# Loads, output products, a split normalisation and the front's dummy products, changed together in an attention and feed-forward kernel on eight cores

### What does this kernel compute?

```python
def _layernorm(x, axis=-1, eps=1e-05):
    m = jnp.mean(x, axis=axis, keepdims=True)
    v = jnp.var(x, axis=axis, keepdims=True)
    return (x - m) / jnp.sqrt(v + eps)
...
        q = jnp.einsum('bsd,hde->bhse', inputs, W_q) + b_q[None, :, None, :]
        k = jnp.einsum('bsd,hde->bhse', inputs, W_k) + b_k[None, :, None, :]
        v = jnp.einsum('bsd,hde->bhse', inputs, W_v) + b_v[None, :, None, :]
        scores = jnp.einsum('bhse,bhte->bhst', q, k) / math.sqrt(head_dim)
        causal = jnp.tril(jnp.ones((seq_len, seq_len), dtype=bool))
        scores = jnp.where(causal[None, None], scores, -jnp.inf)
        attn = jax.nn.softmax(scores, axis=-1)
        wv = jnp.einsum('bhst,bhte->bshe', attn, v).reshape(inputs.shape[0], seq_len, -1)
        return wv @ W_o.T + b_o
...
        gate = jnp.einsum('bsd,hd->bsh', x, wg)
        up = jnp.einsum('bsd,hd->bsh', x, wu)
        h = jax.nn.silu(gate) * up
        return jnp.einsum('bsh,dh->bsd', h, wd)
    x = L0_attn_inputs
    x = x + _layernorm(_L0_attn_ref(_layernorm(x, axis=-1), ...), axis=-1)
    x = x + _layernorm(_L0_ffn_ref(_layernorm(x, axis=-1), ...), axis=-1)
    return x
```

### Which lines change?

- The loads of the residual rows (`x1`, 512 KB), `wo` and `bo`, issued in the front before, wait for the last split part of the first half's keys and queries (`p2_done`), and come in four pieces. The two small loads of the front are one, and the copy of `valid` becomes a task of its own (`flag`).
- The host lays the inputs out so that each partition's share of a load is contiguous; the input's values are the same. The feed-forward weights come in 12 equal pieces.
- The output product: fp32 products of `wv` and `wo` become three float32r products of high and low parts; new tasks wvt_low (VectorE), wo_hi (ScalarE) and wo_lo (GpSimd).
- ln1 of the second half is done by VectorE as the first's is. The last ln4 subtracts the mean ahead of the reciprocal deviation, and adds and scales in one instruction; `x1_mean` (ScalarE) folds ln2's mean in beforehand.
- The dummy products ahead of the first transpose: 9 in bf16, 512 columns wide, become 3 of them, four in fp32 512 wide and four 256 wide, each of 32 rows on a row strip of its own.
- The table of urgencies is another one, so the tasks' order on each engine differs.

```diff
-WARM_UP = 9
+WARM_UP = 3
 WARM_BETWEEN = (1, 4)
...
             k = (X, i)
-            add(("ln1_stat", *k), "vector", 1050 if X == 0 else 1110, ("x_load", X, i), ("ln1_stat", X, 0) if i else None)
-            add(("ln1_scale", *k), "gpsimd", 930 if X else 660, ("ln1_stat", *k), ("ln1_scale", X, 0) if i else None)
-            if X:
-                add(("ln1_norm", *k), "scalar", 1000, ("ln1_scale", *k), ("ln1_norm", X, 0) if i else None)
-            else:
-                add(("ln1_norm", *k), "vector", 660, ("ln1_scale", *k), ("ln1_norm", X, 0) if i else None)
...
-    add(("x1_load", 0), "sync", 500, ("ones",), wire=2000)
-    add(("x1_load", 1), "sync", 1700, ("x1_load", 0), wire=900)
+    for n, wire in enumerate((100, 800, 800, 800)):
+        add(("late", n), "sync", 560, ("KQ_p2", 0, 1, 1), ("late", n - 1) if n else None, wire=wire)
     for n in range(len(W_PIECES)):
         add(("w_load", n), "sync", 520, ("V_out", 0), ("KQ", 0, 1), ("T", 1, 1), ("w_split", 2), ("w_load", n - 1) if n else None, W_BEHIND.get(n),
-            wire=940 if W_PIECES[n][0] < 2 else 650)
...
                     X, n = a
-                    rows = x_keys[X * KEYS + n * 2 * P:X * KEYS + (n + 1) * 2 * P]
-                    sp.dma_start(x_in[:, X, 2 * n:2 * n + 2], rows.rearrange("(t p) d -> p t d", p=P)).then_inc(x_loaded[X][n], 16)
+                    sp.dma_start(x_in[:, X, 2 * n:2 * n + 2].rearrange("p t d -> p (t d)"), x_keys[(X * 2 + n) * P:(X * 2 + n + 1) * P])\
+                      .then_inc(x_loaded[X][n], 16)
                 elif kind == "ones":
                     sp.wait_ge(minus_one_made, 1)
                     ones_rows = k_stack[TERM_ROWS:SCORE_ROWS].rearrange("p x h n -> p (x h) n")
...
-                    sp.dma_start(wp_raw[:, n], w.rearrange("(k p) n -> p k n", p=P)).then_inc(wp_loaded[n], 16)
+                    sp.dma_start(wp_raw[:, n].rearrange("p k n -> p (k n)"), w).then_inc(wp_loaded[n], 16)
                 elif kind == "small":
-                    sp.dma_start(bqk_sb[:].rearrange("p a m -> p (a m)"), bqk).then_inc(small_loaded, 16)
-                    sp.dma_start(valid[:], valid_in).then_inc(small_loaded, 16)
+                    sp.dma_start(small[:], small_in).then_inc(small_loaded, 16)
                 elif kind == "stack":
                     stack_rows(sp, *a)
                 elif kind == "shift":
...
                     sp.wait_ge(*freed("turn", X, b))
                     sp.dma_start(q_stack[TERM_ROWS:SCORE_ROWS, X, heads.start:heads.stop, :].rearrange("p h n -> p (h n)"),
                                  max_t[0:PARTS * n, ring, :]).then_inc(shift_loaded[ring], 16)
-                elif kind == "x1_load" and a[0] == 0:
-                    sp.dma_start(x1[:].rearrange("p x t d -> p (x t) d"), x_own_in.rearrange("(t p) d -> p t d", p=P))\
-                      .then_inc(x1_loaded, 16)
-                elif kind == "x1_load":
+                elif kind == "late" and a[0] == 0:
+                    sp.wait_ge(p2_done[0], 2 * DT)
                     sp.wait_ge(zeroed, 5)
-                    sp.dma_start(bo_sb[0:2 * HIGH_ROW:HIGH_ROW], bo).then_inc(late_loaded, 16)
-                    sp.dma_start(wo_sb[:], wo.rearrange("(k p) n -> p k n", p=P)).then_inc(late_loaded, 16)
-                    sp.dma_start(bv_sb[:], bv).then_inc(late_loaded, 16)
+                    sp.dma_start(bo_sb[0:2 * HIGH_ROW:HIGH_ROW], bo).then_inc(bo_loaded, 16)
+                elif kind == "late" and a[0] == 1:
+                    sp.dma_start(prod[:, 0], wo).then_inc(wo_loaded, 16)
+                elif kind == "late":
+                    X = a[0] - 2
+                    sp.dma_start(x1[:, X].rearrange("p t d -> p (t d)"), x_own_in[X * P:(X + 1) * P]).then_inc(x1_loaded[X], 16)
                 elif kind == "w_load":
-                    n, k, first, last = W_PIECES[a[0]]
-                    w, width = ((wg, HID), (wu, HID), (wd, D))[n]
+                    n, first, last = W_PIECES[a[0]]
+                    w = (wg, wu, wd)[n]
 
                     sp.wait_ge(*full("T", 1, 1))
                     sp.wait_ge(*full("KQ", 0, 1))
                     sp.wait_ge(*freed("V", 0))
                     sp.wait_ge(wp_lo, 3)
-                    sp.dma_start(w_int[:, n, k * width + first:k * width + last], w[k * P:(k + 1) * P, first:last]).then_inc(w_loaded[n], 16)
+                    sp.dma_start(w_int[:, n, first:last], w[:, first:last]).then_inc(w_loaded[n], 16)
                 elif kind == "store":
...
                               .then_inc(scales_done[at], 1)
-                    if (k, X, i) == ("ln1", 0, [1]):
-
-                        pool.wait_ge(small_loaded, 16 * 2)
-                        nc.gpsimd.tensor_copy(sums[:, 0], valid[:].broadcast_to([P, H])).then_inc(v_filled, 1)
+                elif kind == "flag":
+                    pool.wait_ge(small_loaded, 16)
+                    nc.gpsimd.tensor_copy(sums[:, 0], valid.broadcast_to([P, H])).then_inc(flag_copied, 1)
                 elif kind == "stack":
                     stack_rows(pool, *a)
...
                     nc.gpsimd.tensor_tensor(bo_ab[low], bo_sb[low], bo_ab[low].bitcast(F32), ALU.subtract).then_inc(bo_low, 1)
+                elif kind == "wo_lo":
+                    pool.wait_ge(wo_high, 1)
+                    nc.gpsimd.tensor_tensor(wo_b[:], wo_sb, wo_a[:].bitcast(F32), ALU.subtract).then_inc(wo_low, 1)
                 elif kind == "KQ_p2":
                     X, m, side = a
...
                       .then_inc(read_last["vector"], 1)
+                elif kind == "wvt_low":
+
+                    X, k = a
+                    dve.wait_ge(wv_high, X * DT + k + 1)
+                    nc.vector.scalar_tensor_tensor(wv_b[:, k], banks("wvt", X, k)[0][:, 0:ROWS_Q], bv_sb[:, k:k + 1], wv_a[:, k].bitcast(F32),
+                                                   ALU.add, ALU.subtract).then_inc(read_last["vector"], 1)
...
                     X, t = a
-                    dve.wait_ge(rstd_done["ln4", X, t], 1)
-                    ln_norm("ln4", X, t, attn[:, X, t], banks("down0", X)[t][:, 0:D]).then_inc(y_norm[X], 1)
+                    dve.wait_ge(*moments_of("ln4", X, t))
+                    nc.vector.tensor_scalar(attn[:, X, t], banks("down0", X)[t][:, 0:D], mean_rstd("ln4", X, t)[0], None, ALU.subtract)\
+                      .then_inc(y_norm[X], 1)
                 elif kind == "ln3_stat":
                     X, i = a
                     ln_stat("ln3", X, [i], [(x1[:, X, t], x1_done[X], t + 1) for t in range(QT)])
...
                     ln_stat("ln4", X, [i], [(banks("down0", X)[t][:, 0:D], down_done[X], t + 1) for t in range(QT)])
                 elif kind == "ln4_add":
                     X, t = a
-                    dve.wait_ge(scales_done["ln2", X, t], 1)
+                    dve.wait_ge(x1_shifted, t + 1)
                     dve.wait_ge(y_norm[X], t + 1)
-                    nc.vector.scalar_tensor_tensor(attn[:, X, t], attn[:, X, t], ln_scalars("ln2", X, t)["bias"], x1[:, X, t],
-                                                   ALU.add, ALU.add).then_inc(y_done[X], 1)
+                    dve.wait_ge(rstd_done["ln4", X, t], 1)
+                    nc.vector.scalar_tensor_tensor(attn[:, X, t], attn[:, X, t], mean_rstd("ln4", X, t)[1], x1[:, X, t],
+                                                   ALU.mult, ALU.add).then_inc(y_done[X], 1)
 
         @block.scalar
         def _(act):
...
                     act.wait_ge(*full("wvt", X, k))
                     if X == 1:
                         act.wait_ge(*full("attn", 0))
-                    act.wait_ge(late_loaded, 16 * 3)
-                    nc.scalar.activation(wv[:, k], banks("wvt", X, k)[0][:, 0:ROWS_Q], ACT.Identity, bias=bv_sb[:, k:k + 1])\
-                      .then_inc(read_last["scalar"], 1)
+                    nc.scalar.activation(wv_a[:, k], banks("wvt", X, k)[0][:, 0:ROWS_Q], ACT.Identity, bias=bv_sb[:, k:k + 1])\
+                      .then_inc(wv_high, 1)
+                elif kind == "wo_hi":
+                    act.wait_ge(wo_loaded, 16)
+                    nc.scalar.activation(wo_a[:], wo_sb, ACT.Copy).then_inc(wo_high, 1)
...
                     nc.scalar.activation(attn[:, X, t], x1[:, X, t], ACT.Identity, **ln_scalars("ln3", X, t)).then_inc(x3_norm[X], 1)
+                elif kind == "x1_mean":
+                    X, t = a
+                    act.wait_ge(x3_norm[X], t + 1)
+                    act.wait_ge(scales_done["ln2", X, t], 1)
+                    nc.scalar.activation(x1[:, X, t], x1[:, X, t], ACT.Identity, bias=ln_scalars("ln2", X, t)["bias"]).then_inc(x1_shifted, 1)
                 elif kind == "xt_hi":
                     X, = a
...
 
             pe.wait_ge(consts_made, 1)
             keep_busy(WARM_UP)
-            pe.wait_ge(consts_made, 5)
+            pe.wait_ge(consts_made, 4)
+            for width in (BANK, BANK // 2):
+                for n in range(P // 32):
```

(90 more changed lines are left out.)

89 lines of the change are left out of this document (35 added, 54 removed), and 37 rows, old and new, of the table URGENCY.

### Where does the old version spend its time?

One profiled execution on the slowest core, in us unless ns is written; L12 is line 12 of the kernel. 1 busy time (PEld: TensorE's weight loads), 2 busy tenths in 40 slices (PEclk: granted clock), 3 DMA queues, 4 the chain that ended last, 5 costly groups with the idle time before them and its releaser, 6 DMA issues.

```text
span 131.9 us, 3222 instructions; the slowest of 8 cores (127.3 to 131.9 us)
## 1 busy us (share of the span) xinstructions
PE 112.9 (86%) x1020; PEld 77.3 (59%) x1020; DVE 89.4 (68%) x253; ACT 82.9 (63%) x170; POOL 63.4 (48%) x169
## 2 busy tenths in 40 slices
PE   1995993099998999899999999999999799899930
PEld 0253892076594644565554656456664589899920
DVE  1796753065757999999999798680155439837873
ACT  3082798006779999995884796659968603737500
POOL 8415699415897851633262060171097124660660
PEclk9999599559999999999999999999999859999995
DMA  3859999963564875310000000000000000000022
GB/s 80 230 135 284 132 218 218 230 180 88 154 170 101 257 231 155 96 46 3 0 6 1 5 1 1 0 6 1 7 0 0 0 5 5 0 5 0 0 80 80
DMA packets 11647, 10.59 MB, mean 80 GB/s; under 512 B 1871, under 2 KB 11438, under 8 KB 11630
## 3 DMA queue, kind: packets, MB, share of 16 engines
q1 hardware_dynamic: 11246, 9.59, 29.9%
q0 software_dynamic: 384, 0.79, 2.5%
HBM read 4.99 MB, written 0.52 MB: 42 GB/s over the span
## 4 chain that ended last, share of the span: by engine, by line
PE 55%; DVE 8%; POOL 5%; issue 4%; DMA 1%; ACT 0%; DVEq 0%
PE psum L1370 13%; PE psum L1349 12%; PE psum L1262 11%; PE psum L1329 10%; PE psum L1396 4%; DVE junk L976 3%; DVE attn L920 2%; DMA q_stack<-max_t 1%; PE psum L1378 1%; PE psum L1336 1%; PE psum L1384 1%; POOL rest_k L833 1%; POOL part_k L849 1%; PE psum L1403 1%; DVE attn L1074 1%
## 5 line engine op out<-in xcount | busy, mean ns | idle before, releaser
L976 DVE CUSTOM_DVE_ANT_0 junk<-psum,mask 128x256 bf16<-128x256 f32 (+1 forms) x64 | 49.5, 818 | 11.2 <-PE psum L1329 10.3
L1140 ACT ACTIVATE probs<-psum 128x512 f32<-128x512 f32 x64 | 34.9, 613 | 9.4 <-PE psum L1349 8.2
L1329 PE MATMUL psum<-k_stack,q_stack 96*128 96x512 bf16 (+1 forms) x96 | 25.6, 355 | 7.1 <-DMA k_stack<-part_k 5.6
L1349 PE MATMUL psum<-q_stack,k_stack 99*128 99x256 bf16 (+3 forms) x192 | 22.8, 246 | 0.5 <-DMA q_stack<-max_t 0.3
L1349 PEld LDWEIGHTS psum<-q_stack,k_stack 99*128 99x128 bf16 x192 | 15.3, 97 | 8.8 <-issue 1.0
L877 POOL TENSOR_SCALAR_AFFINE_SELECT probs<-probs 128x256 f32<-128x256 f32 x24 | 9.2, 416 | 16.9 <-ACT probs L1140 14.5
L1370 PE MATMUL psum<-probs,v_all 128*32 128x256 f32 (+2 forms) x320 | 17.2, 341 | 0.0
L815 POOL TENSOR_TENSOR rstd<-moments,neg_half 128x1 f32<-128x1 f32 (+1 forms) x16 | 9.6, 599 | 15.3 <-DVE moments L912 15.3
L1329 PEld LDWEIGHTS psum<-k_stack,q_stack 96*128 96x128 bf16 x96 | 7.1, 98 | 14.1 <-issue 7.0
L1370 PEld LDWEIGHTS psum<-probs,v_all 128*32 128x32 f32 x320 | 8.9, 109 | 6.4 <-issue 2.1
L861 POOL CAST max_part<-row_max 128x4 bf16<-128x4 f32 (+2 forms) x14 | 2.6, 189 | 18.0 <-DVE row_max L976 18.0
(11 more groups left out here) (140 smaller groups left out, 218.9 us busy)
## 6 DMA issues: line engine op xcount, KB each, us to landing
k_stack<-part_k SPq DMA_DIRECT2D x24, 128.0 KB, 3.8
x_in<-in_x_keys SPq DMA_DIRECT2D x4, 256.0 KB, 5.7
q_stack<-part_q POOLq DMA_DIRECT2D x12, 64.0 KB, 4.4
w_int<-in_wg SPq DMA_DIRECT2D x4, 192.0 KB, 4.7
q_stack<-part_q SPq DMA_DIRECT2D x12, 64.0 KB, 2.0
w_int<-in_wu SPq DMA_DIRECT2D x4, 192.0 KB, 2.5
w_int<-in_wd SPq DMA_DIRECT2D x6, 128.0 KB, 3.0
x<-in_x_own SPq DMA_DIRECT2D x1, 512.0 KB, 12.8
```

Source lines behind the costliest of these rows:

```text
L976: nc.vector.tensor_tensor_reduce(out=junk[:, at % 2, 0:n], in0=scores, in1=mask[:, S - n:], scale=1.0, scalar=MASKED, op0=ALU.add, op1=ALU ...
L1140: nc.scalar.activation(prob_unit(X, g, q, hh)[:, 0:columns(X, q)], banks("st", *a)[0][:, 0:columns(X, q)], ACT.Exp, scale=HD ** -0.5)\
L1329: ins = nc.tensor.matmul(bank[half][:, 0:width], q_stack[0:TERM_ROWS, X, h, t * P:(t + 1) * P], k_stack[0:TERM_ROWS, half, h, 0:width], st ...
L1349: ins = nc.tensor.matmul(to[:, at:at + n], k_stack[0:SCORE_ROWS, j // KT, g * GROUP + h, (j % KT) * P:(j % KT + 1) * P], q_stack[0:SCORE_R ...
```

### What were the times without the change?

| what | value |
|---|---|
| time, median of 3 runs | 132.16 us (131.98 to 133.15) |
| profiled execution, slowest core (4) | span 131.9 us; the eight cores 127.3 to 131.9 us |
| busy: PE, DVE, ACT, POOL | 112.9, 89.4, 82.9, 63.4 us |
| chain that ended last | PE 55%, DVE 8%, POOL 5% of the span |
| mean granted TensorE clock, core 4 | 0.936 |

### Did it help?

The edit saved 3.9% of the run time.

The changed kernel takes 127.06 us (median of 4 runs, 126.39 to 127.79) against 132.43 us of the kernel before beside it (131.98 to 133.15): ratio 0.9606, 95% interval 0.9551 to 0.9661, so 4% or 5.4 us faster. Its profiled execution took 126.39 us, with spans of 123.3 to 124.6 us.

A forecast was written before the change was run, and what follows sets the result against it. TensorE's waits in the front, then VectorE's maxima and TensorE's products nearly without a gap, set the end. 132.2 - 3.2 (front) - 0.5 - 1.2 (output products) - 0.3 (ln4) = 127.0 us, 8 in 10 between 124.0 and 130.2.

The forecast's parts named there:

- the front: Stretch before the first score, where TensorE waits for own rows' casts and the stacks' DMA: net 3.2 us saved.
- the output products: Twelve float32r products replace four fp32 ones per half: 0.5 us saved in the first half, 1.2 in the second.
- pieces twice as large and contiguous: Load layout in the front: counted with the moved residual rows and wo toward 2 to 3 us of the 5.61.
- an earlier first score would reach the end: Behind the first score, VectorE's maxima and TensorE's products run nearly without a gap, so an earlier start should carry through.
- the queue's term: Residual rows and wo leave the queue in which the stacks travel: 2 to 3 us of TensorE's 5.61 us wait.
- a loss for the bytes that come back later: Behind the maxima's start the moved bytes compete with stacks and feed-forward weights; included in the net 3.2 us, not sized separately.
- GpSimd's wait for the flag: In the front, copying valid held GpSimd 4.01 us and TensorE 1.46 us behind it; the change takes it away.
- The clock's dip at 12 to 16 us: Drop to half clock in the front, behind the idle time; it may go too, with no size given.
- The split last normalisation: The split ln4 at the end of the kernel saves about 0.3 us.
- strongest way to a slower kernel: Row-strip dummy products don't overlap, delaying first transposes by up to 8 us: about 134 us; slower by over 1%: 0.04.

### Why was the prediction right, and which of its terms were not?

**The outcome.** The forecast was 127.0 us (124.0 to 130.2) and the kernel takes 127.06 us, 4% faster than 132.43 us beside it. The total fits better than its terms: the front was sized 1.4 us too small (3.2 us forecast, 4.58 measured), and the output products 1.25 us too large (1.7 forecast, 0.45 measured). That the two cancel is luck.

**The main cause is the late loads.** In the kernel before, 768 KB that nobody needs before the output product and the residual additions (the residual rows, `wo`, with `bo`) were issued in the front, ahead of the copies that fill the score stacks. TensorE then waited 5.2 to 6.3 us for those copies (2.3 to 2.5 us after the change), and VectorE and ScalarE behind it. With nothing but these loads put back into the front, the changed kernel takes 131.59 us: 4.5 of its 5.4 us are gone, and it can't be told from the kernel before (ratio 0.9966, 0.9928 to 1.0004). The first score falls back from 20.21 to 24.53 us (24.79 us before), and the copy that releases it takes 6.00 us to land in place of 2.52 (7.41 before), though it is issued at 17.4 to 18.0 us in all three. With the residual rows alone put back the kernel takes 130.61 us, and with these rows alone moved behind the stacks' copies in the kernel before the first score comes 2.6 us earlier (22.18 us). The prediction named this mechanism as the largest part of the front; right. It also counted on pieces twice as large and contiguous: with all loads put back the layout stays, and the first score is only 0.26 us earlier than before. That an earlier first score would reach the end was right as well: of 4.6 us at the first score, 4.5 are still there at the second half's output product (means of the cores).

**What failed in the front: the size.** The prediction allowed 2 to 3 us for the queue, added something for GpSimd and for the clock, took off a loss for the bytes that come back later, and set 3.2 us net. The loads alone move the first score by 4.3 us (24.53 to 20.21), so the queue's term was too small by 1.3 us or more. The give-back is small: core by core, the stretch from the first score to the second half's output product is 78.42 us before and 78.54 us after, although it holds a first output product that is 0.3 us shorter, so some 0.4 us are lost, to whichever part of the change. In the changed kernel the residual rows are issued at 49.55 and 51.72 us, in a stretch where the DMA share is 0.51, as it was before, and TensorE waits at most 0.3 us for the small copies of the maxima there. That such a loss can be larger the kernel before shows, with its residual rows put right ahead of one of these copies: TensorE waited 2.01 us for it.

**What failed: GpSimd's wait for the flag.** The prediction counted it as a cause, since TensorE waited 1.46 us behind it. That wait was the slowest core's; the median of the eight is 0.49 us. With the flag's copy put back ahead of the own rows' casts alone, GpSimd waits 2.16 us again, its last cast ends at 11.60 us as against 11.42 (medians), and the kernel takes 127.17 us, 0.1 us more. Behind these products stand the stacks' copies. The clock's dip at 12 to 16 us, which the prediction hoped to lose, was on the slowest core alone too.

**What was mis-sized: the output products.** The prediction gave the float32r form 0.5 us in the first half and 1.2 us in the second. By start-to-start times it saves 0.32 us (1.83 to 1.51) and 0.13 us (1.64 to 1.51) at full clock. The 3.59 us on which the second figure rested were at half clock, and only one of the eight cores of the kernel before, the slowest, was so in that stretch. With the fp32 products put back alone the kernel takes 128.33 us, 1.27 us more; that this is more than 0.45 us isn't explained by the durations, and the intervals overlap. The stretch from that product's start to the last ln4 is 0.57 us shorter (20.37 to 19.80). Most of that is something the prediction didn't name: before, TensorE waited 0.42 us for VectorE's normalised rows ahead of the second half's next transposes, on all eight cores; after, on none. Which part of the change did it wasn't tried.

**What was right: the end and the dummies.** The split last normalisation was put at 0.3 us; from the last ln4's statistics to the end of the span it takes 5.73 us before and 5.35 us after (medians, core by core). No run puts it back alone, but the kernels with the new form lie at 5.28 to 5.35 us and the two with the old one at 5.68 and 5.73. The prediction's strongest way to a slower kernel was that the row-strip dummy products run one after another (5.8 us at full clock, 11.5 at half, by its price of 0.48 us for 256 columns). They take 2.44 us, the first transpose starts at 6.48 us as against 6.41 with the old dummies, and the kernel with the old ones takes 127.02 us. The Trainium skill, "TensorEngine Tiling (Array Packing)", section "Key Properties", says that tiles operate independently and can execute matmuls in parallel; the trace agrees, with 2.44 us for what would be 5.8 us or more in sequence, and four products at a time that start within 0.02 us of each other.

**The sum, as measured,** on the mean of the eight cores, whose parts add up: 4.6 us by the first score, 0.2 lost from there to the second half's output product, 0.8 from there to the last ln4 (0.2 of it is the drop on the slowest core of before), and 0.4 at the end: 5.6 us of span. The slowest core, which the time goes by, gained 5.4 us.

### What carries over to other kernels?

- A load that isn't needed soon isn't free because nothing waits for it. Look at what is issued behind it in the same queue and how long that takes to land: here 768 KB cost 4.5 us of a 132 us kernel, and moving them to a stretch with half the DMA share cost 0.4 us at the most. The new place has to be looked at in the same way: in the kernel before, 512 KB put right ahead of a small copy of the maxima kept TensorE waiting 2.01 us for it.
- Another issuing engine's queue, with the load issued 1 us earlier as well, was less than half a cure: 129.27 us, against 130.61 us in the stacks' queue and 127.06 us with the load issued later.
- Price a term on the median of the cores, not on the slowest: the slowest core's drops of the clock made a 0.13 us gain look like 1.2 us.

### What was not expected of the hardware?

- The residual rows loaded in the front by ScalarE spread the cores apart: their spans are 123.5 to 127.6 us, where with the rows in the stacks' queue at that time they are 126.6 to 128.9 and with them late 123.3 to 124.6 us. Why it hits cores 1, 3 and 7 wasn't looked into.
- The drop to half clock at the second output product, seen on one core of eight before, isn't tied to fp32 products: with float32r ones and the residual rows alone loaded in the front it came on four of eight cores. There it stretches output product to ln4 from 19.80 to 21.1 us.
- Eight fp32 products on four row strips, 512 and 256 columns wide, end 2.44 us after they start, at a moment when the bf16 products ahead of them still come 0.43 us apart for 512 columns. From 7.6 us on the same products come 0.22 us apart, and the granted clock reads 1.00 in both places: in this stretch it does not show the pace.
